# Four sublayers in a row with a new masked attention and mixing stage, a merged gated stage, new seams and a new expert order

## Chip, cores, metric

The kernel runs on the 8 cores of one Trainium2 chip, one launch. The metric is device time in microseconds (us) of the slowest core. The batch of 32 sequences of 128 tokens by 128 features is split by sequence: four per core, and the cores exchange nothing.

## The reference, cut

A residual stream passes through eight sublayers, each behind a layer norm without weights. All is float32.

```python
x = x + xattn0(ln(x), ctx)          # 16 heads of 8, keys and values from the 77 rows of ctx
x = x + tree(ln(x))                 # 8 platforms of 255 nodes: silu(x @ W_in.T) on the path taken
x = x + xattn1(ln(x), ctx, mask)    # 16 heads, scores clipped to +-100, masked by the last argument
x = x + moe(ln(x))                  # 16 experts in 4 groups, 4 chosen, relu^2, one shared expert
x = x + slots(ln(x), ctx)           # slot attention, 3 rounds, each ended by a GRU
x = x + gated(ln(x))                # 8 experts of 128x128, 2 kept
x = x + xattn3(ln(x), ctx, mask)    # one head of 128, no weights of its own
x = x + mix(ln(x))                  # channel mixing with the token before

def gated(x):
    logits = x @ gate_w.T + gate_b
    keep = one_hot(top_k(logits, 2)[1], 8).sum(-2)
    gate = softmax(where(keep > 0, logits, -inf))
    return einsum('bsd,edo,bse->bso', x, expert_w, gate) + gate @ expert_b

def xattn3(q, ctx, mask):
    logits = q @ ctx.T / sqrt(128)
    attn = softmax(where(mask < -1.0, mask, logits))
    return where(isnan(attn), 0, attn) @ ctx

def mix(x):                         # x_prev: the row of the token before, 0 for the first
    r = sigmoid((mu_r * x + (1 - mu_r) * x_prev) @ W_r.T)
    k = (mu_k * x + (1 - mu_k) * x_prev) @ W_k.T
    return r * (relu(k) ** 2 @ W_v.T)
```

## The kernel before, in words

Each core holds its four sequences as two pairs (g = 0, 1). The stream `chip.x` stays in SBUF with the tokens on the partitions. A phase is a class with one method per engine (`tensor` PE, `scalar` ACT, `vector` DVE, `gpsimd` POOL, `sync` SP); the program of an engine is those methods one after the other, so **the order of the lines in a method is the order in that engine's queue**, and semaphores (`wait_ge`, `then_inc`) join the engines. No planner orders anything: all is written out by hand. Weights come in by DMAs of SP in the first 30 us or so and stay.

The phases: `Start`; `HeadsAttention` (x0); `TreeFFN`; `HeadsAttention` (x1, clipped); `MoeFFN`; `SlotAttention`; `GatedFFN`; `ContextAttention` (x3); `MixFFN`. Between two phases, for each pair: the last matmuls of the old phase land in PSUM, `add` (L299) adds them to the stream, `statistics` (L240) and GpSimd's `power` (L256) make mean and 1/std, `normalise` (L263, two instructions at L266, one per sequence) writes the normed rows, `turn` (L272) transposes them on TensorE, ScalarE copies them out (`take_turned`) and the new phase begins. Where TensorE would stand meanwhile, `keep_clock` (L225) issues idle bf16 matmuls of 128x256 into a bank that nobody reads. `turn_back` (L291) turns a result that lies with the features on the partitions.

`HeadsAttention` runs in eight units of two heads for all sequences: scores (L643), maximum on VectorE, subtraction there too (x0) or on GpSimd (x1, `subtract`, L681), exponentials on ScalarE (L835), `turn_powers` (L761), copies (`take_powers`, L843), `sum_values` (L775), then `divide`, `turn_heads`, `project_out`. `TreeFFN` runs 32 chunks: logits (L998), silu and path, `product` (L1017). `MoeFFN` routes by the logit of each pair (`route_exps` L1250, 27 small steps per pair on VectorE that end in L1336), spreads the expert weights over partitions (`turn_parts` L1352, `spread_weights`), and multiplies up (L1346) and down (L1375); banks of `up` alternate between two. `GatedFFN` makes the gates (last step L2145), two products of 512 columns per sequence into three pairs of banks (L2064), VectorE scales half of each (L2151), ScalarE the other half (L2113), GpSimd adds the halves (L2163), TensorE adds four parts and the bias by matmuls with the unit matrix (L2079, L2083). `ContextAttention` scales the scores out of PSUM (`scale`), masks, takes the minimum, exponentials, `invert`, `shares`, `test`, `weights`, turns, sums. `MixFFN` turns, pads by one row, scales and mixes on VectorE (`scale`, `mix`), multiplies key and receptance (L2367 is the key's), squares, gates, turns the product back (`finish`).

## Time and profile before

| | |
|---|---|
| median of 3 runs | 233.57 us (230.82 to 233.76) |
| the profiled execution's own time | 233.57 us |
| its span (slowest core, number 7) | 231.8 us |
| spans of the cores | 224.6 to 231.8 us |
| TensorE busy on core 7 | 214.1 us (92%) in 1277 matmuls |
| VectorE busy | 148.2 us (64%) in 502 |
| ScalarE busy | 109.6 us (47%) in 290 |
| GpSimd busy | 47.6 us (21%) in 77 |

The busy time of TensorE counts the idle matmuls too: 255 of them, 36.1 us. A row of the windows below gives the stretch and its length in us, the busy us (and instructions) of PE, PEld, DVE, ACT and POOL, the granted clock, the DMA share and GB/s. A row of a timeline gives start and length in us, engine, line, operation and tiles, how often it ran in a row, and in brackets the idle time before it and what ended it. The granted clock of a core is the mean over its span of the share of full speed that TensorE was given. A stage is read from one core's timeline, by the start of the same instruction at both ends.

### The profile page before, as it was taken

How to read it: one execution, taken by the hardware profiler on the slowest of the kernel's cores; microseconds unless marked ns; L12 is line 12 of the kernel's file. 1: busy time of each engine (PE TensorE's matmuls, PEld its weight loads, DVE VectorE, ACT ScalarE, POOL GpSimd, SP SyncE). 2: the span in 40 equal slices, each digit the busy share in tenths (PEclk: the TensorE clock that was granted, in tenths of full speed). 3: DMA queues.
4: the chain of work that ended last, by engine and by line, in shares of the span. 5: the costliest groups of instructions: out<-in, count | busy, mean ns of one | idle time of the engine just before them, and what ended most of it. 6: DMA issues, size and time to landing. Idle time of an engine off the chain costs nothing.

```text
span 231.8 us, 3757 instructions; the slowest of 8 cores (224.6 to 231.8 us)
## 1 busy us (share of the span) xinstructions
PE 214.1 (92%) x1277; PEld 168.9 (73%) x1277; DVE 148.2 (64%) x502; ACT 109.6 (47%) x290; POOL 47.6 (21%) x77
## 2 busy tenths in 40 slices
PE   8869997999999969997989988999999989999994
PEld 5548887978878757887756846978787764788872
DVE  5497586177688688956476664356677667255662
ACT  2557758334445567556454631556665513403122
POOL 5291401010010255343010011203021121720110
PEclk9999999589999999999999999999999999888888
DMA  6999300000000000000000000000000000000001
GB/s 123 274 324 334 106 3 3 0 0 0 3 0 1 0 0 4 0 4 0 0 1 3 0 0 0 3 0 0 1 4 0 0 3 0 0 0 4 0 0 45
DMA packets 3067, 7.21 MB, mean 31 GB/s; under 512 B 283, under 2 KB 2075, under 8 KB 2664
## 3 DMA queue, kind: packets, MB, share of 16 engines
q1 hardware_dynamic: 3048, 6.97, 10.0%
q8 instruction: 10, 0.16, 0.3%
q14 instruction: 9, 0.07, 0.1%
HBM read 6.71 MB, written 0.26 MB: 30 GB/s over the span
## 4 chain that ended last, share of the span: by engine, by line
PE 70%; DVE 15%; ACT 7%; issue 5%; POOL 2%; POOLq 0%; DVEq 0%; ACTq 0%
PE bank L229 8%; PE bank L775 8%; PE bank L643 6%; PE bank L998 6%; PE bank L1017 5%; PE bank L761 4%; PE bank L1375 4%; PE bank L2064 3%; PE bank L1346 3%; ACT slots_powers L1837 2%; PE bank L2079 2%; PE bank L275 2%; PE bank L1705 1%; DVE xn L266 1%; PE bank L1008 1%
## 5 line engine op out<-in xcount | busy, mean ns | idle before, releaser
L229 PE MATMUL bank<-idle 128*128 128x256 bf16 x255 | 36.1, 301 | 1.0 <-POOL rms_eps L373 1.0
L229 PEld LDWEIGHTS bank<-idle 128*128 128x128 bf16 x255 | 27.2, 108 | 7.4 <-POOL rms_eps L373 1.0
L258 POOL TENSOR_TENSOR ln_rstd<-ln_shifted_var,minus_half 128x2 f32<-128x2 f32 x16 | 11.2, 702 | 97.7 <-DVE ln_shifted_var L252 97.7
L775 PEld LDWEIGHTS bank<-x_v,head_powersT 128*128 128x128 f32 x192 | 25.4, 200 | 0.6
L775 PE MATMUL bank<-x_v,head_powersT 128*128 128x36 f32 x192 | 25.7, 276 | 0.0
L843 ACT COPY head_powersT<-bank 128x384 f32<-128x384 f32 x32 | 15.2, 481 | 14.0 <-PE bank L761 13.9
L1068 ACT ACTIVATE wide<-bank,w_tree_in 128x256 f32<-128x256 f32 (+1 forms) x32 | 13.5, 471 | 15.9 <-DVE tree_decide L1102 15.9
L761 PE MATMUL bank<-w_first,head_powers 128*128 128x128 f32 x96 | 16.0, 279 | 5.2 <-ACT head_powersT L843 2.6
L643 PE MATMUL bank<-x_own_kT,head_qT 128*128 128x308 f32 x64 | 19.5, 426 | 0.7 <-ACT head_qT L713 0.5
L998 PE MATMUL bank<-xnT,w_tree_in 128*128 128x256 f32 (+1 forms) x64 | 18.9, 416 | 0.3 <-ACT wide L1068 0.3
L761 PEld LDWEIGHTS bank<-w_first,head_powers 128*128 128x128 f32 x96 | 11.9, 151 | 8.4 <-issue 3.6
L1017 PE MATMUL bank<-wide,w_tree_out 128*128 128x256 f32 (+1 forms) x64 | 16.5, 379 | 0.0
L1113 DVE SCALAR_TENSOR_TENSOR wide<-bank,w_tree_in,wide 128x256 f32<-128x256 f32 (+1 forms) x32 | 14.0, 479 | 1.6 <-ACT wide L1068 0.5
L998 PEld LDWEIGHTS bank<-xnT,w_tree_in 128*128 128x128 f32 (+1 forms) x64 | 12.5, 207 | 2.7 <-ACT wide L1068 1.1
L643 PEld LDWEIGHTS bank<-x_own_kT,head_qT 128*128 128x128 f32 x64 | 11.0, 190 | 3.7 <-issue 0.8
L266 DVE TENSOR_SCALAR xn<-x_stream,ln_mean_var,ln_rstd 128x128 f32<-128x128 f32 x32 | 11.3, 393 | 3.5 <-POOL ln_rstd L258 3.5
L681 POOL TENSOR_TENSOR head_below<-head_below,head_largest 128x616 f32<-128x616 f32 x8 | 9.8, 1220 | 14.9 <-DVE head_largest L670 14.9
L835 ACT ACTIVATE head_powers<-head_below 128x616 f32<-128x616 f32 x16 | 11.6, 727 | 2.1 <-POOL head_below L681 1.9
L301 DVE TENSOR_TENSOR x_stream<-bank,x_stream 128x256 f32<-128x256 f32 x14 | 5.9, 422 | 10.4 <-PE bank L2083 4.7
L1102 DVE TENSOR_SCALAR tree_decide<-bank,w_tree_in 128x256 bf16<-128x256 f32 x16 | 7.7, 483 | 7.0 <-PE bank L998 6.9
L1017 PEld LDWEIGHTS bank<-wide,w_tree_out 128*128 128x128 f32 (+1 forms) x64 | 10.9, 190 | 1.0
L1375 PE MATMUL bank<-wide,w_moe 128*128 128x256 f32 x36 | 9.8, 395 | 1.1 <-ACT wide L1444 0.8
(250 smaller groups left out, 412.1 us busy)
## 6 DMA issues: line engine op xcount, KB each, us to landing
w_moe<-in_moe SPq DMA_DIRECT2D x1, 1184.0 KB, 16.6
w_tree_in<-in_tree_in SPq DMA_DIRECT2D x1, 1029.0 KB, 9.7
w_tree_out<-in_tree_out SPq DMA_DIRECT2D x1, 1024.0 KB, 12.7
w_gated<-in_gated SPq DMA_DIRECT2D x1, 584.0 KB, 17.4
w_slots<-in_slots SPq DMA_DIRECT2D x1, 580.0 KB, 13.9
w_masks<-in_masks SPq DMA_DIRECT2D x1, 335.8 KB, 10.1
w_x<-in_x SPq DMA_DIRECT2D x1, 323.5 KB, 6.6
x_stream<-in_x SPq DMA_DIRECT2D x2, 128.0 KB, 4.3
```

The source lines that it names most:

```text
L229: self.nc.tensor.matmul(self.bank[:, bank, cols(0)], self.idle[:, :], self.idle[:, 0:1].broadcast_to([128, PAIR * TOK]), start=True, stop= ...
L266: last = self.nc.vector.tensor_scalar(self.xn[:, j, :], self.x[:, j, :], self.mean_var[:, j, 0:1], self.rstd[:, j:j + 1], ALU.subtract, AL ...
L643: last = chip.nc.tensor.matmul(chip.bank[:, self.SCORES + quad, 0:QUAD * KEYS], buf.qT[:, quad, seq(j)], self.context.own_kT[:, j, :, :] . ...
L761: last = nc.tensor.transpose(bank[:, self.TURNED + g, c * TOK:(c + 1) * TOK], padded[:, at:at + 128], chip.ident[:, :])
L775: last = nc.tensor.matmul(bank[:, self.SUMS, self.WIDTH * part:self.WIDTH * (part + 1)], buf.powersT[:, part, c * TOK:(c + 1) * TOK], self ...
L835: nc.scalar.activation(buf.powers[:, i % 2, :, 0:KEYS], buf.below[:, i % 2, :, :], ACT.Exp, scale=self.SCALE).then_inc(self.buf.powers_rea ...
L843: nc.scalar.copy(buf.powersT[:, q % QUADS, :], bank[:, self.TURNED + g, 0:self.CHUNKS * TOK])\
L998: nc.tensor.matmul(bank[0:m, self.IN + k % self.IN_BANKS, cols(0)], w_in[:, at:at + m], chip.xnT[:, cols(g)], start=True, stop=True)\
L1017: nc.tensor.matmul(bank[:, self.OUT[g], cols(0)], w_out[0:m, t, c, :], self.masked[0:m, k % self.BUFFERS, cols(g)], start=(k % self.PER == ...
L1068: nc.scalar.activation(self.act_of[0:m, k % self.BUFFERS, cols(g)], bank[0:m, self.IN + k % self.IN_BANKS, cols(0)], ACT.Silu, bias=b_in[0 ...
L1113: nc.vector.scalar_tensor_tensor(out=self.masked[0:m, k % self.BUFFERS, cols(g)], in0=bank[0:m, self.COUNT + c, cols(0)], scalar=target[0: ...
L1375: nc.tensor.matmul(bank[:, self.OUT[g], cols(0)], w["w_down"][:, k, :], self.units[:, k, cols(g)], start=(n == 0), stop=(n == self.C - 1))\
```

## The change

**Attention.** In x0 the table load for the next phase goes from behind the exponentials of unit 5's step to behind `take_turned`, the last copy; three idle matmuls go, and `turn_powers(7, 0)` stands right behind unit 6's. In x1 VectorE subtracts the maximum of units 0 and 7 itself; the exponentials of unit 7 go between the two copies of unit 6.

**Tree.** The first scores of x1 go into the loop's last step, ahead of `product(14)` and `product(15)` (of 0 to 15), instead of between the two; ScalarE loads its table before the squares.

**Experts.** `up` has four banks for the first pair; `divide` of the last sequence is done in the middle of `score_groups`; the queues of TensorE and ScalarE are put in a new order.

**Gated stage.** The products come in nine pieces; VectorE takes four experts per sequence straight into the stream; ScalarE scales the other four; GpSimd adds those up for three sequences, TensorE for the fourth; the two best gates come from `max` and `max_index` instead of pairwise comparison; pair 0's statistics stand between the takes of the last sequence.

**Masked attention.** The scale goes into the copy behind the turn, the mask replaces in PSUM, the exponentials are not divided: the sum is, by one column at the end. What the masks need is prepared in the slots' phase.

**Mixing.** The factors mu and 1 - mu go into the weights (four products on GpSimd behind the slots), key and receptance are two matmuls each, on the normed rows now and one before; receptance and value come out with the tokens on the partitions, so that nothing is turned back.

The diff, cut:

```diff
@@ -668,6 +668,11 @@
...
+            if i in (0, self.UNITS - 1):
...
+                nc.vector.tensor_tensor(out=below, in0=below, in1=bc(largest, 3, KEYS),
+                                        op=ALU.subtract).then_inc(buf.below_ready, 1)
...
-        chip.keep_clock(pe, 3, self.SCORES)
-        turn_powers(7, 0)
-        sum_values(6, 0)
+        if self.follows:
+            chip.keep_clock(pe, 3, self.SCORES)
+            sum_values(6, 0)
+            turn_powers(7, 0)
+        else:
+            turn_powers(7, 0)
+            sum_values(6, 0)
...
             take_powers(i, 0)
...
+            elif i == self.UNITS - 2 and self.follows:
+                exps(self.UNITS - 1)
             take_powers(i, 1)
             if i == 7:
                 chip.take_turned(act, self.p + 1, 0, BESIDE)
+                if self.next_table:
+                    chip.load_table(self.next_table)
...
-            if i == self.UNITS - 3:
+            if i == self.UNITS - 3 and not self.follows:
                 exps(self.UNITS - 1)
-                if self.next_table:
-                    chip.load_table(self.next_table)
...
-            for i in range(1, self.UNITS):
+            for i in range(1, self.UNITS - 1):
...
@@ -1031,6 +1042,9 @@
...
+            if step == self.CHUNKS // 2 - 1:
+                pe.wait_ge(self.act_ready, self.CHUNKS)
+                self.after.scores(pe, 0)
             if step:
                 product(step - 1)
...
-        pe.wait_ge(self.act_ready, self.CHUNKS)
-        self.after.scores(pe, 0)
         product(self.CHUNKS // 2 - 1)
...
+        chip.load_table(self.next_table)
         self.after.aside.square(act)
         take_out(1)
-        chip.load_table(self.next_table)
...
-        self.after.subtract(pool, 0)
...
@@ -1180,6 +1180,7 @@
...
+    AHEAD = 4
...
+        return self.UP + m % (self.AHEAD if m < self.C else 2)
...
+                pe.wait_ge(self.relu_ready, self.C)
...
         for n in range(4, self.C):
             up(0, n)
+        chip.keep_clock(pe, 3, self.PARTS)
+        chip.turn(pe, self.p, 1, BESIDE)
         product(0, 0)
-        chip.keep_clock(pe, 4, self.SPREAD)
-        chip.turn(pe, self.p, 1, BESIDE)
-        chip.keep_clock(pe, 4, self.SPREAD)
         self.route(pe, 1)
         up(1, 0)
         up(1, 1)
-        chip.keep_clock(pe, 3, self.SPREAD)
         turn_parts(0)
         up(1, 2)
         spread_weights(0, 0)
         spread_weights(0, 1)
-        chip.keep_clock(pe, 4, self.ROUTE)
+        up(1, 3)
+        up(1, 4)
         products(0, 0)
         spread_weights(0, 2)
-        up(1, 3)
         products(0, 1)
+        up(1, 5)
         spread_weights(0, 3)
-        up(1, 4)
-        up(1, 5)
+        up(1, 6)
         products(0, 2)
-        up(1, 6)
         up(1, 7)
         products(0, 3)
         up(1, 8)
+        turn_parts(1)
         product(1, 0)
-        turn_parts(1)
         spread_weights(1, 0)
         spread_weights(1, 1)
...
         take_parts(0)
+        rectify(1, 2)
         square(0, 2)
-        rectify(1, 2)
         rectify(1, 3)
...
         square_shared(1)
         square(1, 0)
+        rectify(1, 5)
         rectify(1, 6)
+        square(1, 1)
         rectify(1, 7)
-        square(1, 1)
         rectify(1, 8)
+        take_parts(1)
         take_out(0)
-        take_parts(1)
         square(1, 2)
         square(1, 3)
+        take_out(1)
         self.after.take_turned(act, 0)
-        take_out(1)
...
-        self.score_groups(dve, step, 0)
-        self.before.divide(dve, SEQS - 1)
+        self.score_groups(dve, step, 0, lambda: self.before.divide(dve, SEQS - 1))
...
         chip.normalise(dve, self.p, 1)
+        self.x3.prepare(dve)
...
+        self.mix.prepare(pool)
...
@@ -2006,64 +2013,83 @@
...
+    PIECES = [(0, 4, 4), (0, 0, 4), (1, 4, 4), (1, 0, 4), (2, 4, 4), (2, 0, 4),
+              (3, 4, 4), (3, 0, 2), (3, 2, 2)]
...
-        for g in PAIRS:
-            chip.turn(pe, self.p, g, TURN[g])
+        chip.turn(pe, self.p, 0, TURN[0])
         w.wait(pe)
-        route()
-        for j in range(self.Y_BANKS):
-            products(j)
+        route(0)
+        chip.turn(pe, self.p, 1, TURN[1])
+        products(0)
+        route(1)
+        for at in range(1, 4):
+            products(at)
         turn_gates()
-        products(self.Y_BANKS)
+        products(4)
+        products(5)
         for j in range(SEQS):
-            add_up(j)
+            biases(j)
+        for at in (6, 7, 8):
+            products(at)
+        add_up(2, self.HALF, self.HALF + 1)
+        add_up(3, self.HALF, GATED)
...
+        def scaled(j):
+            for a in range(self.HALF):
+                e = self.HALF + a
+                act.wait_ge(self.y_ready, self.y_made(j, e))
+                nc.scalar.activation(self.mixed[:, j, a, :], self.place(j, e),
+                                     ACT.Identity, scale=self.gate[:, j, e:e + 1])\
+                    .then_inc(self.by_scalar, 1)
...
+        for j in range(SEQS):
+            last = nc.vector.max(out=self.top[:, j, :], in_=self.logit[:, j, :])
+        step(last)
...
+        for j in range(SEQS):
+            last = nc.vector.max_index(self.top_at[:, j, :], self.top[:, j, :],
+                                       self.logit[:, j, :])
+        step(last)
+        step(nc.vector.tensor_tensor(
+            out=self.match[:, :, :, :], in0=bc(self.top_at[:, :, 0:TOP_GATED], 2, E),
...
+        step(nc.vector.tensor_reduce(self.is_kept[:, :, :], self.match[:, :, :, :], AX.X, ALU.add))
...
+        def take(j, e):
...
+            nc.vector.scalar_tensor_tensor(
+                out=chip.x[:, j, :], in0=self.place(j, e), scalar=self.gate[:, j, e:e + 1],
+                in1=chip.x[:, j, :], op0=ALU.mult, op1=ALU.add).then_inc(self.by_vector, 1)
...
+        for j, e in before_merge:
+            take(j, e)
...
+        nc.vector.tensor_tensor(out=x, in0=x, in1=self.mixed[:, seqs(0), 0, :], op=ALU.add)            .then_inc(self.merged, 1)
...
+        nc.vector.tensor_tensor(out=x, in0=by_seq(bank[:, self.OUT, cols(0)]), in1=x,
+                                op=ALU.add).then_inc(chip.updated, 1)
...
+        take(3, 0)
...
+        nc.vector.bn_stats(chip.stats[:, 0, :], chip.x[:, 0, :])
+        take(3, 1)
...
+        nc.vector.bn_stats(chip.stats[:, 1, :], chip.x[:, 1, :]).then_inc(chip.measured, 1)
+        take(3, 2)
...
+        chip.add(dve, p, 1, bank[:, TURN[0]:TURN[1] + 1, seq(PAIR)])
...
+        for j in range(SEQS - 1):
...
+                self.chip.nc.gpsimd.tensor_tensor(
+                    out=self.mixed[:, j, a, :], in0=self.mixed[:, j, a, :],
+                    in1=self.mixed[:, j, a + 1, :], op=ALU.add).then_inc(self.halved, 1)
...
+            self.chip.nc.gpsimd.tensor_tensor(
+                out=self.mixed[:, j, 0, :], in0=self.mixed[:, j, 0, :],
+                in1=self.mixed[:, j, 2, :], op=ALU.add).then_inc(self.halved, 1)
...
@@ -2222,23 +2328,27 @@
...
-        chip.keep_clock(pe, 34, TURN[0])
...
+        chip.keep_clock(pe, 18, 4)
+        chip.turn(pe, self.p, 0, TURN[0])
+        chip.keep_clock(pe, 3, 4)
+        chip.turn(pe, self.p, 1, TURN[1])
+        scores(0)
+        scores(1)
+        chip.keep_clock(pe, 12, TURN[0])
+        turn_weights(0)
+        chip.keep_clock(pe, 2, TURN[0])
+        turn_weights(1)
+        sums(0)
+        chip.keep_clock(pe, 2, TURN[0])
+        sums(1)
...
-            nc.scalar.copy(chip.xnT[:, cols(g)], bank[:, TURN[g], cols(0)])\
-                .then_inc(chip.xnT_ready, 1)
+            nc.scalar.activation(chip.xnT[:, cols(g)], bank[:, TURN[g], cols(0)], ACT.Identity,
+                                 scale=-self.SCALE).then_inc(chip.xnT_ready, 1)
...
-        def scale(g):
...
-        def invert(g):
...
-        def shares(g):
...
+            total = self.total[:, seqs(g)]
+            nc.vector.tensor_tensor(out=self.valid[:, seqs(g)], in0=total, in1=total,
+                                    op=ALU.is_equal).then_inc(self.tested, 1)
+            nc.vector.reciprocal(self.quotient[:, seqs(g)], total).then_inc(self.inverted, 1)
...
+            nc.vector.copy_predicated(self.weight[:, seqs(g), :],
+                                      bc(self.valid[:, seqs(g)], 2, KEYS),
+                                      self.powers[:, seqs(g), :]).then_inc(self.weights_ready, 1)
...
+        def inverses(g):
...
+            nc.vector.copy_predicated(self.inverse[:, seqs(g)], self.valid[:, seqs(g)],
+                                      self.quotient[:, seqs(g)]).then_inc(self.inverse_ready, 1)
...
+            for a, j in enumerate(range(SEQS)[seqs(g)]):
+                last = nc.vector.scalar_tensor_tensor(
+                    out=chip.x[:, j, :], in0=bank[:, self.OUT + g, seq(a)],
+                    scalar=self.inverse[:, j:j + 1], in1=chip.x[:, j, :], op0=ALU.mult, op1=ALU.add)
...
-        dve.wait_ge(self.mask_in, 16)
-        nc.vector.tensor_scalar(self.masks[:, :, :], self.mask[:, :, :], -1.0, None, ALU.is_lt)
-        nc.vector.tensor_scalar(self.minus_mask[:, :, :], self.mask[:, :, :], -1.0, None, ALU.mult)
-        nc.vector.memset(self.weight[:, :, :], 0.0).then_inc(self.masks_ready, 1)
...
-        for step in (scale, replace, least, invert, shares, test, weights):
-            for g in PAIRS:
-                step(g)
...
@@ -2355,36 +2467,45 @@
...
+            out = by_seq(bank[:, self.K + g, cols(0)])
+            nc.tensor.matmul(out, self.weights[:, self.KEY_NOW, :], self.padded[:, seqs(g), 1:],
+                             start=True, stop=False)
+            nc.tensor.matmul(out, self.weights[:, self.KEY_BEFORE, :],
+                             self.padded[:, seqs(g), 0:TOK], start=False, stop=True)\
...
+            for a, j in enumerate(range(SEQS)[seqs(g)]):
+                out = bank[:, self.R + g, seq(a)]
+                nc.tensor.matmul(out, self.padded[:, j, 1:], self.weights[:, self.GATE_NOW, :],
+                                 start=True, stop=False)
+                last = nc.tensor.matmul(out, self.padded[:, j, 0:TOK],
+                                        self.weights[:, self.GATE_BEFORE, :], start=False, stop=True)
...
+            for a, j in enumerate(range(SEQS)[seqs(g)]):
+                last = nc.tensor.matmul(bank[:, self.V + g, seq(a)], self.square[:, seq(j)],
+                                        w["w_v"], start=True, stop=True)
...
+        chip.turn(pe, self.p, 0, TURN[0])
...
+        pe.wait_ge(self.prepared, 3)
+        chip.keep_clock(pe, 3, 3)
+        chip.turn(pe, self.p, 1, TURN[1])
+        key(0)
+        key(1)
+        receptance(0)
+        value(0)
+        receptance(1)
+        value(1)
...
+    def prepare(self, pool):
...
+        for at, (name, factor) in enumerate((("w_k", w["mu"][:, 1:2]),
+                                             ("w_k", self.one_less_mu[:, 1:2]),
+                                             ("w_r", w["mu"][:, 0:1]),
+                                             ("w_r", self.one_less_mu[:, 0:1]))):
+            last = nc.gpsimd.tensor_scalar(self.weights[:, at, :], w[name], factor, None, ALU.mult)
```

## Rows read from the trace of the kernel before

**Rows 1.** The page's chain that ended last, shares by engine.

```profile
PE 70%; DVE 15%; ACT 7%; issue 5%; POOL 2%; POOLq 0%; DVEq 0%; ACTq 0%
```

**Rows 2.** The list of cores: span and mean granted clock.

```profile
core 1: 224.6 us, clock 1.000
...
core 7: 231.8 us, clock 0.958
```

**Rows 3.** Core 7 in windows; columns in the text above.

```profile
42.00:44.00 2.00, 2.00 (x10) 2.00 (x10) 0.00 (x0) 0.17 (x1) 0.00 (x0) 0.50 0.00 0
...
198.00:200.00 2.00, 2.00 (x11) 1.37 (x9) 0.69 (x1) 1.48 (x7) 2.00 (x2) 0.81 0.00 0
```

**Rows 4.** Timeline of core 7, x0's last units to the tree.

```profile
36.72 1.28 ACT L223 ACT_TABLE_LOAD   x1
...
38.90 0.52 PE L761 MATMUL bank<-w_first,head_powers 128*128 128x128 f32 x3 [1.36 <-ACT head_powersT L843]
...
54.95 1.03 PE L998 MATMUL bank<-xnT,w_tree_in 128*128 128x256 f32 x4
```

**Rows 5.** Timeline of core 1, the same two matmuls.

```profile
37.78 0.52 PE L761 MATMUL bank<-w_first,head_powers 128*128 128x128 f32 x3 [1.36 <-ACT head_powersT L843]
...
51.13 1.03 PE L998 MATMUL bank<-xnT,w_tree_in 128*128 128x256 f32 x4
```

**Rows 6.** Timeline of core 7, end of the tree to the slots.

```profile
77.76 0.99 DVE L723 TENSOR_SCALAR head_qT<-bank,w_x 32x256 f32<-32x256 f32 x2
...
79.01 1.27 PE L643 MATMUL bank<-x_own_kT,head_qT 128*128 128x308 f32 x4
...
108.97 0.52 PE L761 MATMUL bank<-w_first,head_powers 128*128 128x128 f32 x3 [1.19 <-ACT head_powersT L843]
...
112.46 0.20 ACT L1250 ACTIVATE moe_score<-bank 128x32 f32<-128x32 f32 x1 [0.77 <-PE bank L1241]
...
122.71 0.20 ACT L1250 ACTIVATE moe_score<-bank 128x32 f32<-128x32 f32 x1 [0.77 <-PE bank L1241]
...
131.57 0.19 DVE L1336 TENSOR_TENSOR moe_parts<-moe_rest,moe_parts 128x32 bf16<-128x32 f32 x1
...
133.42 0.27 PE L1352 MATMUL bank<-ident,moe_parts 128*128 128x128 bf16 x2
...
141.16 0.44 PE L294 MATMUL bank<-w_first,outT 128*128 128x128 f32 x2 [0.74 <-ACT outT L288]
```

**Rows 7.** Timeline of core 7: a disturbed normalise, then the last three stages.

```profile
85.39 1.49 DVE L266 TENSOR_SCALAR xn<-x_stream,ln_mean_var,ln_rstd 128x128 f32<-128x128 f32 x2
...
188.41 0.60 DVE L266 TENSOR_SCALAR xn<-x_stream,ln_mean_var,ln_rstd 128x128 f32<-128x128 f32 x2
...
207.34 0.60 DVE L266 TENSOR_SCALAR xn<-x_stream,ln_mean_var,ln_rstd 128x128 f32<-128x128 f32 x2
...
220.24 0.60 DVE L266 TENSOR_SCALAR xn<-x_stream,ln_mean_var,ln_rstd 128x128 f32<-128x128 f32 x2
...
225.57 1.22 PE L2367 MATMUL bank<-wide,w_mix 128*128 128x256 f32 x4
```

**Rows 8.** Timeline of core 1, gated stage and masked attention.

```profile
184.61 0.60 DVE L266 TENSOR_SCALAR xn<-x_stream,ln_mean_var,ln_rstd 128x128 f32<-128x128 f32 x2
...
191.04 0.19 DVE L2145 TENSOR_TENSOR gated_gate<-gated_kept,gated_total 128x32 f32<-128x32 f32 x1
...
191.27 3.21 ACT L2113 ACTIVATE wide<-bank,gated_gate 128x128 f32<-128x128 f32 x12 [2.56 <-PE bank L2064]
...
192.56 3.72 POOL L2163 TENSOR_TENSOR wide<-wide 128x512 f32<-128x512 f32 x3 [7.06 <-DVE wide L2151]
...
202.31 0.60 DVE L266 TENSOR_SCALAR xn<-x_stream,ln_mean_var,ln_rstd 128x128 f32<-128x128 f32 x2
...
203.75 0.60 PE L275 MATMUL bank<-w_first,xn 128*128 128x128 f32 x4
...
214.03 0.60 DVE L266 TENSOR_SCALAR xn<-x_stream,ln_mean_var,ln_rstd 128x128 f32<-128x128 f32 x2
```

More of the change, by code:

```diff
@@ L2378, in tensor @@
+            last.then_inc(self.value_ready, 1)
         chip.keep_clock(pe, chip.BETWEEN, 3)
[L2379 to L2380 removed]
+        chip.turn(pe, self.p, 0, TURN[0])
         w.wait(pe)
[L2382 to L2387 removed]
+        pe.wait_ge(self.prepared, 3)
+        chip.keep_clock(pe, 3, 3)
+        chip.turn(pe, self.p, 1, TURN[1])
```

366 lines of the change are left out of this document (180 added, 186 removed).

## The prediction, made before the change was run

> **What bounds the kernel now.** I read the list of cores first, then the clock in short windows, then the chain that ended last, and only then the order of instructions around each edit. The chain lies on TensorE for 70% of the span, on VectorE for 15%, on ScalarE for 7% [rows 1]: TensorE sets the pace, and the rest are places where it stands and waits for a result. So an edit gains where it closes such a wait, or where an idle matmul (the keep_clock calls) stands in front of a real one. The cores are not alike [rows 2]: core 1 ends after 224.6 us at full clock, core 7 after 231.8 at 0.958. The windows of core 7 say where it loses [rows 3]: 0.50 (the lower of the two levels, 1.2 GHz) around 42 us, 0.81 (between the levels) from some 197 us to the end. The time is that of the slowest core: the profiled execution took 233.57 us for a span of 231.8, so 1.8 lie around the span, and 233.57 is also the median of the three runs. I sum against it, on core 7.
>
> **Attention 0 to tree.** ScalarE loads its Silu table for 1.28 us in front of the copies that TensorE needs, and TensorE waits 1.36 [rows 4]. After the change the load stands behind the last of these copies, and the wait shrinks to the end of one copy (0.3, an estimate): the three keep_clock matmuls that go had filled nothing else. That is -1.4 with the new order's 0.3 counted. But the load now stands ahead of take_sums of the last sequence; the division on VectorE waits for that, the transposition of the heads for the division, and in TensorE's queue the third logit product stands behind it. I give back 0.5 (between nothing and the whole 1.28): **-0.9**, bounds -1.4 and -0.1.
>
> **The half-rate stretch behind it.** Core 7 drops to 0.50 right after that wait; core 1 had the same wait and did not drop. Between the same two matmuls core 7 takes 54.95 - 38.90 = 16.05, core 1 51.13 - 37.78 = 13.35 [rows 4, 5]: the drop costs 2.70. Without the wait I take it as gone on the slowest core: **-2.7**, bounds -2.7 and 0.
>
> **Tree to attention 1.** The first scores are put ahead of the last but one pair of products. They need the queries that VectorE finishes at 77.76 + 0.99 = 78.75; they started at 79.01 before [rows 6]. So they gain 0.2 at most, TensorE waits in front of them, and two products that used to run in that gap come after (four passes of this shape take 1.03 with their latency, some 0.85 of the queue [rows 4]). The tree's result, its turning back, the statistics and the second pair's normalise all stand behind those products: +0.85 - 0.2 = **+0.6**, bounds +0.2 and +0.9. That VectorE now subtracts the maximum of unit 0 itself falls in the time in which it waits for the turned result: nothing. The Exp table load goes ahead of the squares on ScalarE, which nobody waits for before some 10 us: nothing, up to 1.3 if it reached the first exponentials.
>
> **End of attention 1.** Unit 7's subtraction goes from GpSimd to VectorE, its exponentials between the two copies of unit 6. TensorE waited 1.19 ahead of unit 7's transposition at 108.97 [rows 6]. Laid out anew, that transposition starts at 108.3, and since the sums of unit 6 are by then done, the routing exponentials move from 112.46 to some 111.55: **-0.9**, bounds 0 (VectorE's add of pair 0 is queued behind the subtraction and sets the end) and -1.2.
>
> **Experts.** Three steps. First, the division of the last sequence moves ahead of five small score steps, about 1.1 us at 0.19 and a gap each [rows 8], less a wait of some 0.3 for its sums; four banks let the up products run on past the rectification. The projection, the second pair's normalise, its turn and its routing hang on this: 122.71 - 112.46 = 10.25 becomes 8.7, **-1.55** (bounds -0.8, -2.2). Second, two up products replace idle matmuls, and the second pair's parts are turned ahead of a product: they were ready at 131.57 + 0.19 and turned at 133.42 [rows 6]. This 1.66 is the most that the order can give: **-1.4** (0, -1.66). Third, the last output copy goes ahead of the slots' copy in ScalarE's queue, TensorE waited 0.74 for it [rows 6]: **-0.55** (-0.3, -0.74).
>
> **Gated stage.** It takes 207.34 - 188.41 = 18.93 on core 7, 202.31 - 184.61 = 17.70 on core 1 [rows 7, 8]. Core 1 first. The second routing is queued behind an expert product: +0.2. The rank steps become four max, four max_index and two small steps: -0.4 (-0.8, +0.4). Behind the gate (191.23) lies what shrinks: GpSimd's sums of 512 columns (four of about 1.24 [rows 8]) and twenty additions of TensorE. Now VectorE takes its half straight into x: 12 takes of 128 columns at 0.30 to 0.36 (the normalise's 0.60 for two is the nearest), 3.9, two adds of 0.42 (256 columns each; an estimate, between one take and the two normalises' 0.60), pair 0 done 4.7 after the gate. ScalarE's 16 scaled copies at 0.27 and the copy of the turned gates end by 5.1, GpSimd's nine 128-column sums (0.32 to 0.6 each; I take 0.43, near a quarter of its sum) just behind. Pair 0's statistics woven into four takes (2.6) and pair 1's add and statistics (1.5) follow: 202.31 becomes 200.0, -2.3. On core 7 at 0.81 the additions that go were dearer: **-3.0**, bounds -1.5 and -4.
>
> The mixing layer's four weight products of GpSimd now start right behind the second power of the slots, beside this stage's second normalise. Such neighbours disturb each other: a normalise took 1.49 for two beside a GpSimd subtraction against 0.60 [rows 7]. The turn has 0.25 of slack behind the first routing, so I charge **+0.1**, bounds 0 and +0.9. The Trainium skill (SBUF — State Buffer, Who interferes with whom) speaks against the change here: a VectorE instruction in a two-port mode and a GpSimd one exclude each other for a whole instruction. By that rule the sum would be 0.3 to 0.9 worse; the row agrees with the rule.
>
> **Masked attention.** On core 1 its first transposition starts at 203.75, though the first pair was normalised at 202.91: 26 idle matmuls stood before it [rows 8]; 18 end in time. Scaling moves into a copy that exists; the inversion, product and test of full rows become single columns; the mask preparation moves to a place where VectorE waits. Given back: the add has two instructions per pair. On core 1 11.72 (214.03 - 202.31) becomes 10.1; on core 7, 12.90 (220.24 - 207.34), idle matmuls cost more: **-2.4**, bounds -1.2 and -3.
>
> **Mixing layer.** VectorE's eight scaling instructions and two turnings go. TensorE gets two more key products and eight products of half the columns for two: at 0.81 two products of 256 take 1.22 [rows 7], so +1.2 and +1.2 on a solid queue against some 2.4 of removed chain: **0**, bounds -0.8 and +0.8.
>
> **Sum.** 233.57 - 0.9 - 2.7 + 0.6 - 0.9 - 1.55 - 1.4 - 0.55 - 3.0 + 0.1 - 2.4 = **220.9 us**.
>
> **Rivals.** (1) The half-rate stretch stays or moves: the seam keeps a wait of about 0.6, and in the experts three idle matmuls are all that fills about 1.3 us before the second turn, a gap like the 1.36 that core 7 paid for and core 1 did not. 220.9 + 2.7 = 223.6; chance 0.27. (2) The new expert order does not do what it says, because VectorE's 54 routing steps and eight weighings bind it anyway: steps one and two give 0.3 instead of 2.95, 223.6; against it speaks the 1.66 that the parts lay ready. Chance 0.12. (3) The 0.81 does not come, or only at the very end, since the kernel is over sooner: the last three stages are 43.4 us on core 7 and 40.0 on core 1 [rows 2, 7, 8], so 220.9 - 3.4 = 217.5; chance 0.14. (4) Slower than before: the denser queue brings the 0.81 early. 3.4 us per 43.4 is 8%; to eat the 12.7 it must hold 160 us longer, that is from about 30 us on; over 2% slower it cannot get by this alone, or barely. The Trainium skill (TensorE: Matmul & The Clock Gate, Part 1) knows a current limit that holds a whole die at 13/16 while several cores work densely. By that rule nearly the whole kernel would run at 0.81 on all cores; the trace has core 1 at 1.000 on average. Chance 0.02.
>
> **How the numbers follow.** The forecast has 0.45. Its own range is 218.5 to 223: the terms' bounds do not all fall on one side. With rivals 1 to 3 it widens to 216.5 to 226.5; outside lie a half-rate stretch together with a failed expert order, and all good bounds at once. A measurement of this kernel tells about 2% (4.7 us) from no change. Faster by more, below 228.9, holds in the forecast and in rivals 1 to 3: 0.95. Within 2%: 0.03. Slower: 0.02.
>
> **What would show it.** Right: on the slowest core no wait over 0.7 us before unit 7's transposition in attention 0 and no 0.50 near 42 us; routing exponentials of the second pair under 9 us after the first's; parts of the second pair turned within 0.5 us of their last step; gated 15.5 to 16.5 us from normalise to normalise, masked attention 10 to 11. The tree's seam should show TensorE waiting for the queries at its first scores. Wrong: a stretch of 0.50 between the experts' up products and their first spread; VectorE takes that cost over 0.4 each, so that GpSimd and ScalarE are done long before pair 0; the mixing layer longer than 12 us.

## The result: 218.5 us, and where the 15 us went

The changed kernel takes **218.5 us** (median of 4 runs, 218.42 to 218.58) against 233.64 before; the ratio is 0.935, with a 95% interval of 0.9332 to 0.9369. That is 2.4 below the forecast of 220.9, at the very edge of the forecast's own range (218.5 to 223), and 1.0 above rival 3, the case without the 0.81. The times of before lie in two groups, 230.0 to 231.3 and 233.3 to 234.7 us, and the profiled execution, whose cores 2, 3, 6 and 7 have the 0.81, belongs to the upper one; against the medians of before on two other chips, 230.1 and 230.3, the change gains 11.6 to 11.8 us, not 15.1.

The cores of the profiled execution after (218.45 us, span 216.7), and two windows of core 7, columns as in [rows 3]:

```profile
core 1: 214.6 us, clock 1.000
core 2: 216.7 us, clock 0.992
...
core 7: 216.3 us, clock 0.992
```

```profile
84.00:88.00 4.00, 3.77 (x15) 2.72 (x14) 1.85 (x5) 1.18 (x3) 1.22 (x1) 0.57 0.02 4
200.00:204.00 4.00, 3.87 (x33) 3.10 (x33) 2.67 (x19) 2.10 (x10) 0.00 (x0) 1.00 0.00 0
```

Against [rows 2, 3] two things are seen. Core 7 is at 1.00 in its last stages, where it had 0.81. And the stretch at 0.50 near 42 us is gone, but another one stands at 84 to 88, on cores 0, 2 and 7; core 1, without it, ends 2 us earlier.

The stages, from the start of one normalise (the first of its pair) to the next, in us. Core 1 ran at full clock in both profiles, so its columns show the work alone:

| stage | core 7 before | after | core 1 before | after |
|---|---|---|---|---|
| start to tree, pair 0 | 38.91 | 37.87 | 37.79 | 37.36 |
| tree, pair 0 to pair 1 | 13.88 | 10.94 | 11.18 | 10.95 |
| tree, to attention 1's pair 0 | 18.34 | 18.34 | 18.34 | 18.33 |
| the same, pair 0 to pair 1 | 14.26 | 15.13 | 14.26 | 15.12 |
| attention 1, to the experts' pair 0 | 23.58 | 25.20 | 23.58 | 23.85 |
| the same, pair 0 to pair 1 | 10.49 | 8.65 | 10.48 | 8.66 |
| experts, to the slots' pair 0 | 19.48 | 17.32 | 19.49 | 17.32 |
| the same, pair 0 to pair 1 | 4.94 | 4.45 | 4.94 | 4.46 |
| slots | 44.53 | 44.54 | 44.55 | 44.56 |
| gated stage | 18.93 | 14.78 | 17.70 | 14.80 |
| masked attention | 12.90 | 9.42 | 11.72 | 9.42 |
| mixing layer to the span's end | 11.56 | 9.66 | 10.57 | 9.77 |

The core 7 columns add up to the spans, 231.8 and 216.3. The rows of its timeline that answer to [rows 4, 6, 7] (unit 7's turn; the last heads' turn ahead of the third logit product; first scores; normalise of attention 1's second pair with GpSimd's subtraction beside it, and its turn; the last three stages; GpSimd's first weight product beside a normalise):

```profile
37.11 0.52 PE L766 MATMUL bank<-w_first,head_powers 128*128 128x128 f32 x3 [0.33 <-ACT head_powersT L852]
...
42.27 0.41 PE L699 MATMUL bank<-w_first,head_out 128*128 128x128 f32 x2 [0.64 <-DVE head_out L903]
...
75.02 1.27 PE L643 MATMUL bank<-x_own_kT,head_qT 128*128 128x308 f32 x4 [0.90 <-DVE head_qT L728]
...
82.28 1.49 DVE L266 TENSOR_SCALAR xn<-x_stream,ln_mean_var,ln_rstd 128x128 f32<-128x128 f32 x2
...
82.44 1.25 POOL L686 TENSOR_TENSOR head_below<-head_below,head_largest 128x616 f32<-128x616 f32 x1 [0.90 <-DVE head_largest L670]
...
83.82 0.44 PE L275 MATMUL bank<-w_first,xn 128*128 128x128 f32 x2 [0.79 <-DVE xn L266]
...
182.44 0.60 DVE L266 TENSOR_SCALAR xn<-x_stream,ln_mean_var,ln_rstd 128x128 f32<-128x128 f32 x2
...
183.38 0.60 DVE L266 TENSOR_SCALAR xn<-x_stream,ln_mean_var,ln_rstd 128x128 f32<-128x128 f32 x2 [0.33 <-POOL ln_rstd L258]
...
183.65 0.72 POOL L2580 TENSOR_SCALAR wide<-w_mix 128x128 f32<-128x128 f32 x1
...
188.84 0.19 DVE L2198 TENSOR_TENSOR gated_gate<-gated_kept,gated_total 128x32 f32<-128x32 f32 x1
...
189.06 2.16 DVE L2206 SCALAR_TENSOR_TENSOR x_stream<-bank,gated_gate,x_stream 128x128 f32<-128x128 f32 x8
...
193.52 0.42 DVE L2220 TENSOR_TENSOR x_stream<-bank,x_stream 128x256 f32<-128x256 f32 x1
...
197.22 0.59 DVE L266 TENSOR_SCALAR xn<-x_stream,ln_mean_var,ln_rstd 128x128 f32<-128x128 f32 x2
...
206.64 0.59 DVE L266 TENSOR_SCALAR xn<-x_stream,ln_mean_var,ln_rstd 128x128 f32<-128x128 f32 x2
...
208.50 0.60 PE L2475 MATMUL bank<-wide 128*128 128x256 f32 x2
```

Core 1's experts (both routings' exponentials, the last step of the second pair's parts, their turn, the last turning back), to be read against [rows 6]:

```profile
107.89 0.20 ACT L1255 ACTIVATE moe_score<-bank 128x32 f32<-128x32 f32 x1 [0.77 <-PE bank L1246]
...
116.54 0.20 ACT L1255 ACTIVATE moe_score<-bank 128x32 f32<-128x32 f32 x1 [0.24 <-PE bank L1246]
...
125.28 0.19 DVE L1343 TENSOR_TENSOR moe_parts<-moe_rest,moe_parts 128x32 bf16<-128x32 f32 x1
...
125.91 0.28 PE L1360 MATMUL bank<-ident,moe_parts 128*128 128x128 bf16 x2
...
133.32 0.44 PE L294 MATMUL bank<-w_first,outT 128*128 128x128 f32 x2 [0.24 <-ACT outT L288]
```

The second routing follows the first after 8.65 instead of 10.25, the parts lie 0.44 instead of 1.66 before they are turned, and the last wait is 0.24 instead of 0.74.

### The profile page after: what moved, and what is told of

Same layout as the page of the kernel before. It is cut to its first block, busy times and chain, and to the rows that moved or that the text cites. A ratio compares the mean times of both kernels' runs of the same rounds, so it can differ in the third digit from the quotient of the medians.

```text
span 216.7 us, 3689 instructions; the slowest of 8 cores (214.5 to 216.7 us)
## 1 busy us (share of the span) xinstructions
PE 200.2 (92%) x1222; PEld 159.1 (73%) x1222; DVE 147.9 (68%) x521; ACT 109.9 (51%) x290; POOL 46.9 (22%) x84
## 4 chain that ended last, share of the span: by engine, by line
PE 66%; DVE 19%; ACT 7%; issue 5%; POOL 2%; POOLq 0%; DVEq 0%; ACTq 0%
PE bank L780 8%; PE bank L643 6%; PE bank L1028 5%; PE bank L229 5%; PE bank L1009 5%; PE bank L766 5%; PE bank L1384 4%; ACT slots_powers L1842 2%; PE bank L1354 2%; PE bank L2090 2%; PE bank L275 2%; DVE xn L266 2%; PE bank L1710 2%; DVE ln_stats L243 1%; POOL ln_rstd L258 1%
## 5 line engine op out<-in xcount | busy, mean ns | idle before, releaser
L229 PE MATMUL bank<-idle 128*128 128x256 bf16 x204 | 28.1, 293 | 1.0 <-POOL rms_eps L373 1.0
L780 PEld LDWEIGHTS bank<-x_v,head_powersT 128*128 128x128 f32 x192 | 24.6, 195 | 0.8 <-issue 0.3
L229 PEld LDWEIGHTS bank<-idle 128*128 128x128 bf16 x204 | 21.3, 105 | 5.2 <-POOL rms_eps L373 1.0
L780 PE MATMUL bank<-x_v,head_powersT 128*128 128x36 f32 x192 | 25.0, 271 | 0.0
L852 ACT COPY head_powersT<-bank 128x384 f32<-128x384 f32 x32 | 15.1, 479 | 15.1 <-PE bank L766 14.8
L643 PE MATMUL bank<-x_own_kT,head_qT 128*128 128x308 f32 x64 | 20.4, 444 | 1.6 <-DVE head_qT L728 1.4
L1009 PE MATMUL bank<-xnT,w_tree_in 128*128 128x256 f32 (+1 forms) x64 | 17.3, 385 | 0.3 <-ACT wide L1080 0.2
L1009 PEld LDWEIGHTS bank<-xnT,w_tree_in 128*128 128x128 f32 (+1 forms) x64 | 11.4, 189 | 2.8 <-ACT wide L1080 1.5
L844 ACT ACTIVATE head_powers<-head_below 128x616 f32<-128x616 f32 x16 | 11.6, 727 | 2.3 <-POOL head_below L686 1.6
L275 PE MATMUL bank<-w_first,xn 128*128 128x128 f32 x32 | 6.8, 293 | 4.3 <-DVE xn L266 4.1
L665 DVE SCALAR_TENSOR_TENSOR head_below<-bank,x_limit 128x308 f32<-128x308 f32 x16 | 6.9, 472 | 4.5 <-PE bank L643 4.5
```

What stands on the lines that cost most here:

```text
L229: self.nc.tensor.matmul(self.bank[:, bank, cols(0)], self.idle[:, :], self.idle[:, 0:1].broadcast_to([128, PAIR * TOK]), start=True, stop= ...
L643: last = chip.nc.tensor.matmul(chip.bank[:, self.SCORES + quad, 0:QUAD * KEYS], buf.qT[:, quad, seq(j)], self.context.own_kT[:, j, :, :] . ...
L780: last = nc.tensor.matmul(bank[:, self.SUMS, self.WIDTH * part:self.WIDTH * (part + 1)], buf.powersT[:, part, c * TOK:(c + 1) * TOK], self ...
L852: nc.scalar.copy(buf.powersT[:, q % QUADS, :], bank[:, self.TURNED + g, 0:self.CHUNKS * TOK])\
L1009: nc.tensor.matmul(bank[0:m, self.IN + k % self.IN_BANKS, cols(0)], w_in[:, at:at + m], chip.xnT[:, cols(g)], start=True, stop=True)\
```

## The experiments

The theory: the gain is the sum of shortened chains, stage by stage, plus stretches of lower clock that go or move. The rivals: an edit buys nothing because something else binds its stage, or a stretch of lower clock has another cause than the wait ahead of it. Each kernel but `before_gated_new` is the changed one with the edit shown. They ran in three groups on three chips: kernels 1, 3, 11 and 12; 4, 5, 8 and 9; 2, 6, 7 and 10. Medians of before there were 230.34, 230.12 and 233.63, and each ratio is to the runs of before in its group. The changed kernel itself ran beside the third group only (218.53), so differences to it in the first two are across chips.

**1. Attention 0's table load back in its old place** (`x0_table_back`)

```diff
                 chip.take_turned(act, self.p + 1, 0, BESIDE)
-                if self.next_table:
-                    chip.load_table(self.next_table)
...
                 exps(self.UNITS - 1)
+                if self.next_table:
+                    chip.load_table(self.next_table)
```

> The changed kernel with the Silu table load of attention 0 back ahead of the copies; the idle matmuls stay out. Theory A (that wait is what dropped cores to 0.50 near 42 us): the wait of some 1.4 us ahead of unit 7's turn is back, some cores drop to 0.50 near 41 us, 221.4 to 222.2 us. Theory B (the drop of before had another cause, the order of the idle matmuls for instance): the wait costs itself alone, 219.2 to 219.6 us.

Measured 224.22 us, ratio 0.9731 (0.9704 to 0.9759): the signs of theory A, at a time outside both ranges. TensorE stands for 1.69 us, not 1.4, and cores 3 to 7 stay at 0.50 for some 10 us (core 7 before: some 7). The turn's row on core 4, and its windows:

```profile
38.81 0.52 PE L766 MATMUL bank<-w_first,head_powers 128*128 128x128 f32 x3 [1.69 <-ACT head_powersT L852]
```

```profile
40.00:44.00 4.00, 4.00 (x22) 4.00 (x21) 0.00 (x0) 0.85 (x2) 0.00 (x0) 0.50 0.00 0
44.00:48.00 4.00, 4.00 (x13) 3.35 (x13) 1.07 (x4) 1.38 (x4) 0.00 (x0) 0.50 0.00 0
```

All eight cores drop here, and all eight again behind 88 us. A busy column of 4.00 in 4 us says nothing of the clock.

**2. The whole end of attention 0 as before** (`x0_seam_old`): as 1, and the three idle matmuls too.

```diff
         else:
+            chip.keep_clock(pe, 3, self.SCORES)
             turn_powers(7, 0)
```

> The changed kernel with the whole end of attention 0 as before: table load ahead of the copies and three idle matmuls ahead of unit 7's turn. Theory A (the idle matmuls keep part of the cores from the drop): fewer than eight cores at 0.50 near 42 us, for some 2.7 us each, 221.3 to 222.3 us. Theory B (only the place of the load decides): all eight drop there, as with the load alone, 223.4 to 224.5 us.

Measured 222.26 us, ratio 0.9547 (0.9419 to 0.9675): theory A. Only three cores drop near 42 us. Windows of core 7, which does, and of core 2, which doesn't:

```profile
40.00:44.00 4.00, 4.00 (x25) 4.00 (x24) 0.00 (x0) 1.00 (x3) 0.00 (x0) 0.61 0.00 0
```

```profile
40.00:44.00 4.00, 3.84 (x25) 2.86 (x25) 1.43 (x4) 1.99 (x6) 0.00 (x0) 1.00 0.00 0
```

So with the wait the stretch is back; with the three idle matmuls in front, which also shorten the wait from 1.69 to 1.36, it takes some cores instead of all. In the ten profiles without this wait none of 80 cores drops here. The 3.7 us against 218.53 for the unedited kernel on the same chip answer to the prediction's 0.9 and 2.7.

**3. The tree's first scores behind `product(14)` again** (`tree_scores_back`)

```diff
-            if step == self.CHUNKS // 2 - 1:
-                pe.wait_ge(self.act_ready, self.CHUNKS)
-                self.after.scores(pe, 0)
             if step:
                 product(step - 1)
...
+        pe.wait_ge(self.act_ready, self.CHUNKS)
+        self.after.scores(pe, 0)
         product(self.CHUNKS // 2 - 1)
```

> The changed kernel with the first scores of attention 1 put back between the last two pairs of tree products; VectorE keeps unit 0's subtraction. Theory A (TensorE's wait of 0.90 us for the queries starts the half-rate stretch on cores 0, 2 and 7, and the two products behind it delay the second pair): no 0.50 between 84 and 88 us on any core, second pair's normalise 14.3 to 14.8 us behind the first's instead of 15.1, 216.2 to 216.8 us. Theory B (the drop belongs to the 0.79 us wait for the normalise behind it, which stays): the stretch stays, 217.7 to 218.1 us.

Measured 218.11 us, ratio 0.9473 (0.9456 to 0.949): theory A's signs at the seam, with the time of theory B. The second pair comes 14.57 us behind the first (15.12 unedited), no core drops at 84 to 88, but cores 2 and 6 drop at 108 to 112, at the experts' first products. The stretch moved. Core 2:

```profile
108.00:112.00 4.00, 4.00 (x18) 3.26 (x17) 2.79 (x15) 1.89 (x6) 0.00 (x0) 0.63 0.00 0
```

The kernel doesn't separate the two waits as meant: the one for the normalise, 0.79 unedited, is only 0.23 here.

**4. The whole old seam** (`tree_seam_old`): as 3, and unit 0's subtraction on GpSimd.

```diff
-            if i in (0, self.UNITS - 1):
+            if i == self.UNITS - 1:
...
+        self.after.subtract(pool, 0)
         self.chip.power(pool, self.p + 1, 1)
```

> The changed kernel with the whole seam from the tree to attention 1 as before: first scores between the last two pairs of products, unit 0's subtraction on GpSimd. Theory A (the new seam costs its queue and its waits): second pair's normalise 14.26 us behind the first's as before (15.12 after the change, 14.57 with the scores alone put back), and no 0.50 at 84 to 88 us: 217.4 to 217.7 us if a half-rate stretch comes elsewhere instead, 216.2 to 216.5 if none comes. Theory B (the new seam gives back later what it takes, in attention 1): 218.3 to 218.7 us.

Measured 217.32 us, ratio 0.9434 (0.9412 to 0.9457): theory A, a little under its range. The seam is 14.26 on every core, nothing is given back in attention 1 (23.85 as after the change), and one core of the profile, 4, again drops late:

```profile
108.00:112.00 4.00, 4.00 (x15) 3.00 (x15) 2.67 (x15) 1.86 (x6) 0.00 (x0) 0.57 0.00 0
```

**5. Idle matmuls in the two waits** (`tree_guard`): order unchanged.

```diff
                 pe.wait_ge(self.act_ready, self.CHUNKS)
+                chip.keep_clock(pe, 7, self.after.SCORES)
                 self.after.scores(pe, 0)
...
             if i == 0 and self.follows:
+                chip.keep_clock(pe, 6, self.TURNED)
                 chip.turn(pe, self.p, 1, self.turn_bank(1))
```

> The changed kernel with 7 idle matmuls ahead of attention 1's first scores and 6 ahead of the turn of its second pair, where TensorE stands 0.90 and 0.79 us. Theory A (those two waits bring the half-rate stretch): no 0.50 between 84 and 88 us on any core; the idle matmuls fit in the waits; 217.0 to 217.5 us, or 218 if the stretch moves to the start of the experts. Theory B (it is not the waits but the matmuls of 36 columns around them): the stretch stays, 218.4 to 218.8 us.

Measured 217.25 us, ratio 0.9457 (0.9421 to 0.9492). Theory A: no core of the profile drops at 84 to 88. But one of its four runs took 218.66, with one core's span at 216.8 us where none of the other three runs has one over 215.4, so a stretch may still have come there. All eight runs of the unedited kernel took 218.4 to 218.7. On core 4:

```profile
73.68 0.94 PE L229 MATMUL bank<-idle 128*128 128x256 bf16 x7
...
82.43 0.83 PE L229 MATMUL bank<-idle 128*128 128x256 bf16 x6
```

```profile
84.00:88.00 4.00, 3.94 (x27) 3.35 (x27) 3.13 (x7) 2.72 (x7) 1.76 (x2) 1.00 0.00 0
```

**6. The old seam with six idle matmuls in attention 1's tail** (`seam_old_idle6`): as 4, and

```diff
         if self.follows:
-            chip.keep_clock(pe, 3, self.SCORES)
+            chip.keep_clock(pe, 6, self.SCORES)
             sum_values(6, 0)
```

> The changed kernel with the old seam from the tree to attention 1, and six instead of three idle matmuls in attention 1's tail, against the half-rate stretch that came at 108 to 112 us on one core with the old seam alone. Theory A (idle matmuls ahead of it keep the clock): no 0.50 at 108 to 112 us, three more at 0.115 each on the path at most, 216.6 to 217.0 us. Theory B (the stretch does not depend on them): some core drops as before, 217.4 to 217.9 us.

Measured **216.73 us**, ratio 0.931 (0.9225 to 0.9394), the best of all: 1.8 us under the unedited kernel on the same chip. The three more cost 0.11 us (8.77 instead of 8.66 from the experts' first pair to the second). No core of the profile drops before its last 10 us, and no core's span in the four runs is over 215.0 us; in kernel 4, on another chip, three of four runs have cores at 215.5 to 215.8. Core 4:

```profile
108.00:112.00 4.00, 3.82 (x22) 3.06 (x21) 3.53 (x24) 2.81 (x8) 0.00 (x0) 1.00 0.00 0
```

**7. The changed kernel again** (`after_again`)

> The changed kernel, unedited, beside the three others of this group. 218.3 to 218.7 us; 0.50 at 84 to 88 us on some of the cores, at no fixed ones, and no 0.81 at the end.

Measured 218.53 us (218.52 to 218.71), ratio 0.9388 (0.9303 to 0.9474). The profile has 0.50 behind 84 us on cores 4 and 6 this time, where it was 0, 2 and 7.

**8. The experts' phase of before** (`moe_old`)

```diff
-        self.score_groups(dve, step, 0, lambda: self.before.divide(dve, SEQS - 1))
+        self.score_groups(dve, step, 0)
+        self.before.divide(dve, SEQS - 1)
...
-    AHEAD = 4
```

The orders on TensorE and ScalarE are those of before too.

> The changed kernel with the experts' phase of before (division of the last sequence behind the score steps, two banks, old order on TensorE and ScalarE). Theory A (the order is worth what the prediction's three steps say, 3.5 us): the second routing 10.25 us behind the first instead of 8.65 and the rest 1.7 longer, 221.5 to 222.0 us. Theory B (VectorE's routing steps bind the stage anyway): 218.8 to 219.3 us.

Measured 221.74 us, ratio 0.9631 (0.9615 to 0.9647): theory A, rival 2 of the prediction is out. On core 1 the routings are 10.24 apart again:

```profile
107.83 0.20 ACT L1250 ACTIVATE moe_score<-bank 128x32 f32<-128x32 f32 x1 [0.77 <-PE bank L1241]
...
118.07 0.20 ACT L1250 ACTIVATE moe_score<-bank 128x32 f32<-128x32 f32 x1 [0.77 <-PE bank L1241]
```

**9. The old counts of idle matmuls in the masked attention** (`x3_idle_old`)

```diff
-        chip.keep_clock(pe, 18, 4)
+        chip.keep_clock(pe, chip.BETWEEN, 4)
...
-        chip.keep_clock(pe, 12, TURN[0])
+        chip.keep_clock(pe, 34, TURN[0])
```

> The changed kernel with the counts of idle matmuls that the masked attention had before: 26 instead of 18 ahead of the first turn, 34 instead of 12 behind the scores. Theory A (the shorter chain is worth nothing unless the idle matmuls shrink with it): 8 and some 21 of them at 0.115 stand in the way, 10.9 to 12.2 us from normalise to normalise instead of 9.42, 220.2 to 221.5 us. Theory B (they are cover and cost nothing): 218.3 to 218.7 us.

Measured 220.83 us, ratio 0.9575 (0.9544 to 0.9607): theory A. On core 1 the stage takes 207.20 - 195.52 = 11.68, against 11.72 before the change: with the old counts the whole gain of the shorter chain is gone.

```profile
195.52 0.60 DVE L266 TENSOR_SCALAR xn<-x_stream,ln_mean_var,ln_rstd 128x128 f32<-128x128 f32 x2
...
198.69 3.94 PE L229 MATMUL bank<-idle 128*128 128x256 bf16 x34
...
202.47 0.38 PE L2320 MATMUL bank<-w_first,x_weight 128*77 128x128 f32 x2
...
207.20 0.60 DVE L266 TENSOR_SCALAR xn<-x_stream,ln_mean_var,ln_rstd 128x128 f32<-128x128 f32 x2
```

Fewer of the 34 alone would have gained nothing there: in the kernel before, on core 1, TensorE still waits 0.21 for the weights when they have ended, and in the rows above it doesn't. What the 26 cost by themselves is not shown. Core 1 before:

```profile
209.69 0.68 PE L2214 MATMUL bank<-w_first,x_weight 128*77 128x128 f32 x4 [0.21 <-DVE x_weight L2300]
```

**10. The mixing layer of before** (`mix_old`)

```diff
             self.chip.power(pool, self.p + 1, u)
-        self.mix.prepare(pool)
```

and `MixFFN` as it was.

> The changed kernel with the mixing layer of before, and so without the four weight products of GpSimd in the gated stage. Theory A (the removed chain of VectorE is worth more than the added products of TensorE): the layer takes 10.6 us from its first normalise to the end instead of 9.8, 219.2 to 219.6 us. Theory B (they cancel, as the prediction summed): 218.3 to 218.8 us. If GpSimd's products disturbed the gated stage's second normalise, up to 0.9 comes off again there.

Measured 219.36 us, ratio 0.9418 (0.9332 to 0.9505): theory A, 0.83 over the unedited kernel. From the normalise at 204.62 to the end of core 0's span (215.1) are 10.5 us, 9.7 unedited (214.6 - 204.91). The gated stage is as long without GpSimd's products (14.80).

**11. The gated stage of before** (`gated_old`): class `GatedFFN` and `count_larger` as they were.

```diff
-        for at in (6, 7, 8):
-            products(at)
-        add_up(2, self.HALF, self.HALF + 1)
-        add_up(3, self.HALF, GATED)
+        for j in range(SEQS):
+            add_up(j)
```

> The changed kernel with the gated stage of before. Theory A (that stage's own density on TensorE, its additions among it, brings the 0.81): 17.7 us at full clock instead of 14.8, and 0.81 is back from some 8 us into the stage on cores 2, 3, 6 and 7, which costs up to 3.4 more: 223.5 to 225 us. Theory B (the 0.81 came from what lies before the stage, or from the time that the kernel lasts): no 0.81, 221.2 to 221.7 us.

Measured 221.51 us, ratio 0.9611 (0.9564 to 0.9658): the time of theory B. The stage takes 17.71 instead of 14.80 (core 0: 180.72 to 198.43), and no window shows 0.81.

**12. Before, with the new gated stage alone** (`before_gated_new`)

```diff
-    Y_BANKS, ROUTE, OUT = 3, TURN[0], (TURN[1], 2)
...
+    PIECES = [(0, 4, 4), (0, 0, 4), (1, 4, 4), (1, 0, 4), (2, 4, 4), (2, 0, 4),
+              (3, 4, 4), (3, 0, 2), (3, 2, 2)]
```

> The kernel before with the new gated stage alone. Theory A (the old gated stage brings the 0.81): it is gone, 233.6 - 2.9 - 3.4 = 227.3 us, between 226.8 and 227.8. Theory B (it comes from what lies before the stage, or with time): 0.81 from some 197 us as before, 230.0 to 231.0 us.

Measured 227.06 us, ratio 0.9862 (0.9845 to 0.988), and no 0.81 in the profile. The number is theory A's only by chance: on this chip before takes 230.34, and 230.34 - 2.91 = 227.4 is the stage alone. So 11 and 12 agree on the stage's price, 2.9 to 3.3 us, and don't settle where the 0.81 comes from.

The profiled execution of this kernel is its fastest, 224.49 us; the other four took 226.94 to 227.17. It has the wait of 1.36 ahead of unit 7's turn on all eight cores, and none of them drops behind it. Core 7:

```profile
39.00 0.52 PE L761 MATMUL bank<-w_first,head_powers 128*128 128x128 f32 x3 [1.36 <-ACT head_powersT L843]
```

```profile
40.00:44.00 4.00, 3.87 (x31) 3.44 (x31) 0.94 (x3) 1.17 (x5) 0.00 (x0) 1.00 0.00 0
```

**Together.** Put back one at a time, the end of attention 0 costs 3.73 us (kernel 2), the experts 3.21, the masked attention 2.30, the mixing layer 0.83 and the gated stage 2.98, and the tree's old seam gains 1.21, each against 218.53. That is 11.8, and before at 230.1 to 230.3 is 11.6 to 11.8 over the changed kernel. The end of attention 1 was not put back alone, and its 0.94 is read from the traces; with it the terms add up to within about 1 us.

## Why the prediction was right, and where it missed

| step | predicted | measured at full clock |
|---|---|---|
| attention 0 to tree | -0.9 | -0.83 |
| half-rate stretch near 42 us | -2.7 | -2.70 (core 7); 1.35 come back at 84 us |
| tree to attention 1 | +0.6 | +0.86 |
| end of attention 1 | -0.9 | -0.94 |
| experts, three steps | -1.55, -1.4, -0.55 | -1.60, -1.34, -0.34 |
| gated stage (core 1) | -2.3 | -2.90 |
| GpSimd's weight products | +0.1 | 0 |
| masked attention (core 1) | -1.6 | -2.30 |
| mixing layer | 0 | -0.80 |
| 0.81 in the last three stages | stays | gone: 3.4 on core 7 |

The total fell inside the range partly by luck: the 0.81 that went and three sizes taken too small made the kernel faster than the sum, and a new half-rate stretch and a dearer seam slower. Two of the stated signs missed, the gated stage (15.5 to 16.5 us, measured 14.8) and the masked attention (10 to 11, measured 9.42).

**The seams and the experts** came near the sum. Attention 0: up to the normalise 0.60 less, counted from the one at 10.20 and 10.37 on core 1, then 0.23. The wait of 1.36 is 0.33, and the 0.5 given back stands as a wait of 0.64 ahead of the last heads' turn. Two thirds of the tree's price are the order (14.57 to 15.12), the rest is VectorE's subtraction once the scores are back; "nothing" for it was wrong in that arrangement (14.26 to 14.57).

**The half-rate stretch** is where step and rival met. The step said that the stretch goes with its wait, and kernels 1 and 2 show that at this place it comes back with it. Rival 1 said that a stretch stays or moves, and looked for it in the experts; it came one seam earlier, right behind the wait of 0.79 for the second normalise and some 9 us behind the wait for the queries that the prediction had named, and cost half of the 2.7. With both waits filled (kernel 5) the profile and three of four runs are without it; which of the two brings it is not shown. In kernels 3 and 4 a stretch stands later, at the experts' first products, and with three more idle matmuls some 5 us ahead of that place (kernel 6) it isn't there.

The wait alone doesn't decide, though. Kernel 12's profile has the 1.36 on eight cores without a drop. And in the tree's old seam TensorE stands longer still, 1.76 us on every core of the profiles of before, 4, 6 and 12, and none of these 32 cores drops in the 10 us behind it. Core 7 before:

```profile
84.16 0.52 PE L761 MATMUL bank<-w_first,head_powers 128*128 128x128 f32 x3 [1.76 <-issue]
```

What else has to come together is open.

**The 0.81** is the step that failed. The sum kept it and gave its absence 0.14. Rival 3 priced it at 3.4 us, but the sum had already taken 1.5 of these by charging the gated stage and the masked attention at core 7's price (-3.0 and -2.4 instead of -2.3 and -1.6); without the 0.81 the same terms give 219.0, not 217.5. After the change it isn't there: core 7's last stages take what core 1's take. In the last group six of seven executions of before had cores at 231.4 to 232.9 us with a mean clock of 0.949 to 0.958, and the sixteen executions of kernels 2, 6, 7 and 10 on the same chip had none under 0.975. No profile after the change, nor of any of the twelve kernels, has a stretch of 0.81 in these stages. What sets it off wasn't found. It differs between chips too: in the second group no execution of before was over 230.5 us or had a core under 0.975. The density of the old gated stage was the guess, and kernel 11 has that stage without the 0.81; but on that chip only two of seven executions of before had it, so this is no proof either way. The Trainium skill (TensorE: Matmul & The Clock Gate, Part 1) has a current limit that holds a whole die at 13/16 while several of its cores work densely. The traces differ: before the change cores 2, 3, 6 and 7 were at 0.81 and the other two of each die weren't, and after it no core is, with TensorE busy for 92% of the span.

**Three sizes** were off on the same side. In the gated stage the takes are 0.27 each (eight in 2.16, 0.30 to 0.36 assumed) and what follows pair 0's update takes 3.28, not 4.1; pair 0 is updated 4.91 after the gate, 4.7 predicted. The masked attention's chain became 2.30 shorter instead of 1.6, and in the mixing layer the removed chain was worth 0.80 more than the added products; no run says which removed instruction was counted too short. The mixing layer's "solid queue" is right (208.50 on, no waits for 2 us), but its matmuls start 1.86 us behind the normalise, where the old ones had 2.75 on core 1 (214.03 to 216.78): scaling and mixing had stood in front of them, and eight idle matmuls ahead of each.

**The neighbours on SBUF** cost nothing here. The second normalise takes 0.60, GpSimd's first product 0.72 beside it and 0.60 later: VectorE had started 0.27 ahead. The 1.49 of before is still there at 82.28, where GpSimd's subtraction starts at 82.44, between the normalise's two instructions. The Trainium skill (SBUF — State Buffer, Who interferes with whom) says that the one that issues first keeps the shared ports and the other waits. The trace agrees.

## What to carry to other kernels

Read the granted clock core by core before costing an edit, for behind a wait of 1.4 us a drop cost 2.7 more here. With that wait gone a drop came at a later place, and not only behind a wait; so look at the later stages in the same edit. Idle matmuls in the waits cost nothing here (the seam took 14.97 instead of 15.12), and three more in a queue without a wait cost 0.11. When a chain gets shorter, shorten the idle matmuls that were counted to fit it, or they become the chain. A term that belongs to a stretch of lower clock goes into the sum with a bound of its own, not into the stages that it slows.

## What the runs showed of the hardware

- The stretch at 0.50 falls on other cores in each execution (0, 2, 7, then 4 and 6), with the same instructions on all eight. The Trainium skill (TensorE: Matmul & The Clock Gate, Part 1) says that the observation runs on its own schedule and not from the kernel's start. The trace agrees.
- It can begin without a wait right ahead of it: in kernels 3 (core 2) and 4 (core 4) at 109.1 and 108.3 us, where the rows of the 5 us before it show matmuls of 36, 128, 16 and 256 columns and TensorE busy for 0.98 us or more of each us. And TensorE can stand for 1.76 us without one, as the 32 cores above show.
- Cores whose clock fell during the start, at 10 to 16 us (core 4 after; 0, 1, 4 and 5 in kernel 3; 24 cores in twelve profiles), showed no other stretch at 0.50 before the last 10 us. Kernel 1 is the exception: its cores 3 and 4 dropped there, near 40 us and near 90.
